# GpSimd takes two mixes and the recurrence's arguments of the second element, and four more bursts of thrown-away products, in a fused RWKV and mixture-of-experts block

## The chip, the cores and the metric

One core of one Trainium2 chip runs the whole program, in one launch. The metric is device time in microseconds (us) for that launch; lower is better. The kernel before takes 950.15 us (median of 3 runs, 943.55 to 954.62).

## What is computed

The input `x` holds 8 elements (sequences) of 512 tokens and 128 channels, in float32. Two residual blocks follow each other, each fed with a layer norm of the stream.

```python
# block 1 (RWKV): time mix, then channel mix
xa = ln(x); xs = shift(xa)                       # shift: one token back
k = (xa*tm_k + xs*(1-tm_k)) @ Wk                 # likewise v with tm_v, Wv
r = sigmoid((xa*tm_r + xs*(1-tm_r)) @ Wr)
wkv = scan over tokens, per channel, with a running maximum pp and sums aa, bb
x = x + (r*wkv) @ Wo
xc = ln(x); xs = shift(xc)
kv = square(relu((xc*cm_k + xs*(1-cm_k)) @ Wck)) @ Wcv
x = x + sigmoid((xc*cm_r + xs*(1-cm_r)) @ Wcr) * kv
# block 2: attention of 16 heads of 8, then the best 2 of 8 experts
q, k, v = h@Wq, h@Wk, h@Wv;  x = x + softmax(q k^T / sqrt(8)) v @ Wo
w, idx = top_k(softmax(ln(x) @ Wg), 2)
x = x + sum over the two of w * (gelu(ln(x)@W1[e]+b1[e]) @ W2[e] + b2[e])
```

The recurrence is turned into three scans along the tokens. A first scan makes the running maximum `PP`; from it come four arguments (the decay `PP_old + w - PP_new`, `k - PP_new`, and `-max(d,0)` and `min(d,0)` of `d = k + u - PP_old`), one exponential takes all four, and two further scans give the sums `BB` and `AA`.

## The kernel before, in words

The layout is channels on the 128 partitions and 512 tokens along the free dimension, one element at a time. The order of the work is written out by hand. Time is cut into turns, and a turn `n` into 32 slots. In turn `n` each engine walks through the slots, and at each slot a table (`HEAD`, `TAIL`, `CORE`, `POST`, one set per engine) says which step is due. In turn `n` the "core" (the attention) belongs to element `n`, the "tail" (the second half of the time mix, the channel mix, the projections for attention) to element `n+1`, the "head" (first norm, mixes, K, V and R, the arguments of the recurrence) to element `n+2`, and "post" (expert routing) to element `n-1`. All engines run in order; they meet at semaphores.

The prologue is what lies before attention is in full flow. It begins in turn -2 at slot 20 with the head of element 0, and goes on in turn -1 with the tail of element 0, in which no engine has attention work until slot 26; there element 0's scores begin (`score`, six slots ahead) and the head of element 1 runs beside them. Turn 0 is the first with all roles but "post".

The steps that matter here, with their lines:

- DVE (VectorE) `head_mixes`, through the helper `mix` (L1434, one scalar_tensor_tensor of 128x512): for each element MK, MV and MR from `D` (the difference of a token and the one before) and `XA`. They stand at slot 26 of the head, behind that slot's row maximum.
- TensorE `head_k`, `head_v`, `head_r` at slots 27, 30 and 31 (L1137, L1143, L1148); each waits for its mix.
- DVE `wkv_args` at slot 29: the maximum scan (L1460), then the decay (L1461) and `DD` (L1463); `wkv_args_2` at slot 30: L1468, L1470 and L1471, then `args_ready`. ScalarE `wkv_exps` at slot 31.5 waits for `args_ready` and takes the exponential of all 4x512 values (L964). Both engines have other work queued behind.
- GpSimd, in its order around there: `head_norm` (21; its Z0 at L737), `head_shift` (22.5; L727), `head_sigmoid` (28; L747), `residual_2` of the tail's element (31.5; L805, four instructions), and in the next turn at slot 0 `side` (L752, waits for the exponentials), `wkv_out` (L761, L762), `side_2` (L755, gives `n2_ready`) and `wkv_sum` (L769, L770).
- DVE in the next turn: `wkv_bb` at 0.5 (L1476, waits for the exponentials), `wkv_aa` at 2 (L1481, waits for `side`), `wkv_n1` at 5 (L1486), the reciprocals (L1493), `wkv_out` at 6.5 (L1500, gives `g_ready`).
- TensorE's tail: `time_mix_out` at slot 7 (with Wo, L1116 through `to_tokens`, waits for `g_ready`), `rows_1` at 10 (transposes, L1110), the channel mix (L1169, L1116, L1184), `rows_2` at 22.5 (L1110), `project_k` and `project_q` at 23 (L1116), the turning of K and Q (L1104), and the scores: `score` (L1240), read by the row maximum `maximum` on DVE (L1557), and later `score_t` (L1256), read by ScalarE's exponential (L1037).
- `keep_clock(name, b)` (L1121 to L1123): TensorE products of 128x128 by 128x128 whose result nobody reads. `WARM` says how many stand at which place: 6 after the first rows of element 0, 12 after its Wo product, 8 after its second rows. Each is two matmul records in the trace.

Each score pair (two heads) fills two banks; for element 0 the first eight pairs alternate between two such pairs of banks, so a pair waits for the row maximum of the pair two before it, and from then on for that of the pair just before it.

Of the kernel before, what the change touches and what calls it, by code (L numbers as in the profile page):

```python
# [31 lines left out]
ALU = mybir.AluOpType  # L32
# [3 lines left out]
P = 128  # L36
# [48 lines left out]
def build(nc, t, out):  # L85
    x = t["L0_attn_x"]
    B, T, C = x.shape
# [30 lines left out]
    with ExitStack() as ctx:  # L118
# [6 lines left out]
        def sig(name, per=1, start=0):  # L125
            return Signal(ctx.enter_context(nc.semaphore(name)), per, start)

        def sem(name):
            return ctx.enter_context(nc.semaphore(name))
# [7 lines left out]
        rows = sb("rows", [NV + E * NF, P])  # L137
        cols = sb("cols", [P, NV + E * NF])
        ident = sb("ident", [P, P])
        half = sb("half", [P, NT])  # L140
        iota = sb("iota", [P, E])
        wdec = sb("wdec", [P, 1])
        wrow = sb("wrow", [P, T])
        col = {n: cols[:, i:i + 1] for i, n in enumerate(VEC)}
# [15 lines left out]
        XA = early([T + 1])  # L160
        D = early([T])
        MK = early([T])
        MV = early([T])
# [180 lines left out]
        h_rstd = sig("h_rstd")  # L344
        zh_ready = sig("zh_ready", NT)
        hd_ready = sig("hd_ready")
        hmix_ready = sig("hmix_ready", 3)
        a_stats = sig("a_stats", 2)
        a_rstd = sig("a_rstd", 2)
        za_ready = sig("za_ready", 2 * NT)  # L350
        d_ready = sig("d_ready")
        mix_ready = sig("mix_ready", 2)
        args_ready = sig("args_ready")
        exps_ready = sig("exps_ready")
        r_ready = sig("r_ready")
# [321 lines left out]
        def _(pool):  # L677
# [63 lines left out]
            def head_shift(b):  # L741
                if b > 0:
                    shift(b, "ZA").then_inc(hd_ready.sem, 1)

            def head_sigmoid(b):
                pool.wait_ge(use(b, "R").taken, use(b, "R").after)
                pool.tensor_scalar(R[:, :], R[:, :], 0.5, 0.5, ALU.mult, ALU.add).then_inc(r_ready.sem, 1)  # L747
# [140 lines left out]
            for b in (1, 3):  # L888
# [27 lines left out]
            plan(9, 27, get, 6, range(8), [G4 + i for i in (6, 7, 8, 9, 9, 10, 11, 12)])  # L916
            plan(10, 12, get, 7, range(8))

            HEAD = {21: (head_norm,), 22.5: (head_shift,), 28: (head_sigmoid,)}
            TAIL = {0: (side, wkv_out, side_2, wkv_sum,), 5: (norm_1, tail_shift,), 8.5: (residual,), 10.5: (square,), 11: (sigmoid,),  # L920
                    19: (norm_2,), 31.5: (residual_2,)}
            CORE = {8: (keep,)}
            POST = {6: (c_norm,), 16: (positions,)}
# [171 lines left out]
        def _(pe):  # L1095
# [20 lines left out]
                    last = pe.matmul(chunk(dst, c), chunk(src, c), w, start=True, stop=True)  # L1116
                return last

            WARM = {('rows', 0): 6, ('wo', 0): 12, ('xc', 0): 8}

            def keep_clock(name, b):  # L1121
                for _ in range(WARM.get((name, b), 0)):
                    pe.matmul(psT[:, 0, 0:P], ident[:, :], ones[:, :], start=True, stop=True)  # L1123

            def head_rows(b):
                if b > 0:
# [4 lines left out]
            def head_k(b):  # L1131
                if b == 0:
                    pe.wait_ge(s_kvr, 16 * 3)
                pe.wait_ge(hmix_ready.sem, hmix_ready.at(b, 1))
                if b > 0:
                    pe.wait_ge(use(b, "K").taken, use(b, "K").before)
                pe.matmul(use(b, "K").bank, sq["L0_attn_Wk"][:, :], MK[:, :], start=True, stop=True).then_inc(use(b, "K").full, 1)  # L1137
                keep_clock("k", b)

            def head_v(b):  # L1140
                pe.wait_ge(hmix_ready.sem, hmix_ready.at(b, 2))
                pe.wait_ge(use(b, "V").taken, use(b, "V").before)
                pe.matmul(use(b, "V").bank, sq["L0_attn_Wv"][:, :], MV[:, :], start=True, stop=True).then_inc(use(b, "V").full, 1)  # L1143

            def head_r(b):
                pe.wait_ge(hmix_ready.sem, hmix_ready.at(b, 3))
                pe.wait_ge(use(b, "R").taken, use(b, "R").before)
                pe.matmul(use(b, "R").bank, sq["L0_attn_Wr"][:, :], MR[:, :], start=True, stop=True).then_inc(use(b, "R").full, 1)  # L1148
                keep_clock("r", b)

            def time_mix_out(b):
                if b == 0:
                    pe.wait_ge(s_sq, N_SQ)
                pe.wait_ge(g_ready.sem, g_ready.at(b, 1))
                pe.wait_ge(use(b, "wo").taken, use(b, "wo").before)
                to_tokens(use(b, "wo").bank, GT, sq["L0_attn_Wo"][:, :]).then_inc(use(b, "wo").full, 1)
                keep_clock("wo", b)
# [6 lines left out]
            def channel_mix_in(f):  # L1164
                def step(b):
                    if f == 0:
                        pe.wait_ge(mix_ready.sem, mix_ready.at(b, 1))
                    pe.wait_ge(use(b, f"kk{f}").taken, use(b, f"kk{f}").before)
                    pe.matmul(use(b, f"kk{f}").bank, chunk(wck, f), MK[:, :], start=True, stop=True).then_inc(use(b, f"kk{f}").full, 1)  # L1169
                return step  # L1170

            def receptance(b):
                pe.wait_ge(mix_ready.sem, mix_ready.at(b, 2))
                pe.wait_ge(use(b, "rr").taken, use(b, "rr").before)
                to_tokens(use(b, "rr").bank, MR, sq["L0_attn_Wcr"][:, :]).then_inc(use(b, "rr").full, 1)

# [213 lines left out]
        def _(dve):  # L1390
# [41 lines left out]
            def mix(dst, name):  # L1432

                return dve.scalar_tensor_tensor(out=dst[:, :], in0=D[:, :], scalar=col[name], in1=XA[:, 0:T],  # L1434
                                                op0=ALU.mult, op1=ALU.add)
# [14 lines left out]
            def head_mixes(b):  # L1450
                if b == 0:
                    shift_first("ZA").then_inc(hd_ready.sem, 1)
                dve.wait_ge(hd_ready.sem, hd_ready.at(b, 1))
                for m, n in ((MK, "L0_attn_tm_k"), (MV, "L0_attn_tm_v"), (MR, "L0_attn_tm_r")):
                    mix(m, n).then_inc(hmix_ready.sem, 1)

            def wkv_args(b):
                dve.wait_ge(use(b, "K").taken, use(b, "K").after)

                own_h.link(dve.tensor_tensor_scan(PP[:, 1:T + 1], wrow[:, :], K[:, :], NEG, ALU.add, ALU.max))  # L1460
                dve.scalar_tensor_tensor(out=EE[:, 0, :], in0=PP[:, 0:T], scalar=wdec[:, 0:1], in1=PP[:, 1:T + 1],  # L1461
                                         op0=ALU.add, op1=ALU.subtract)
                own_h.step(dve.scalar_tensor_tensor(out=DD[:, :], in0=K[:, :], scalar=col["L0_attn_time_first"],  # L1463
                                                    in1=PP[:, 0:T], op0=ALU.add, op1=ALU.subtract))

            def wkv_args_2(b):
                own_h.begin(b, 3)
                dve.tensor_tensor(EE[:, 1, :], K[:, :], PP[:, 1:T + 1], ALU.subtract)  # L1468
                own_h.wait()
                dve.tensor_scalar(EE[:, 2, :], DD[:, :], 0.0, -1.0, ALU.max, ALU.mult)  # L1470
                dve.tensor_scalar(EE[:, 3, :], DD[:, :], 0.0, None, ALU.min).then_inc(args_ready.sem, 1)  # L1471
                own_h.end()
# [41 lines left out]
            def mixes(b):  # L1514
                if b == 0:
                    shift_first("xc").then_inc(d_ready.sem, 1)
                dve.wait_ge(d_ready.sem, d_ready.at(b, 1))
                for m, n in ((MK, "L0_attn_cm_k"), (MR, "L0_attn_cm_r")):
                    mix(m, n).then_inc(mix_ready.sem, 1)

            def stats_2(b):
                own_a.begin(b, 4)
# [243 lines left out]
```

## Time and profile before

| | us |
|---|---|
| median of 3 runs | 950.15 |
| lowest, highest | 943.55, 954.62 |
| the profiled execution, by the clock around it | 947.48 |
| its span in the trace | 945.8 |
| TensorE busy, share of the span | 84% |
| VectorE (DVE) busy | 73% |
| ScalarE (ACT) busy | 63% |
| GpSimd (POOL) busy | 44% |
| mean granted TensorE clock | 0.925 of 2.4 GHz |

The profile is of one execution. PE is a TensorE matmul, PEld its weight load. In a row of the timeline the first number is the start (us from the span's start), the second how long the merged group lasted; in brackets stands how long the engine sat idle before it and what released it. The tiles of the first block lie in one large buffer and appear as `RW`, the four banks used for scores and thrown-away products as `psB`.

### The profile page before, as it was taken

The numbers are of one execution on the slowest core, as the hardware profiler recorded it, in microseconds if no ns is written. First come the engines' busy times: TensorE is split into PE (matmuls) and PEld (weight loads), VectorE is DVE, ScalarE is ACT, GpSimd is POOL, SyncE is SP. The second block draws the span as 40 slices with busy tenths as digits, with TensorE's granted clock in tenths as the row PEclk, the third lists the DMA queues.
The fourth block names the chain that finished last, engine by engine and source line by source line (L and its number), as shares of the span: only waits on it lengthen the run. The fifth ranks groups of instructions, "written<-read, shape, count | busy, mean of one in ns | idle before, by whom it ended". The sixth has DMA issues, their size and how long they took to land.

```text
span 945.8 us, 16011 instructions
## 1 busy us (share of the span) xinstructions
PE 798.1 (84%) x5376; PEld 503.3 (53%) x5376; DVE 688.8 (73%) x1379; ACT 597.2 (63%) x1016; POOL 417.6 (44%) x496
## 2 busy tenths in 40 slices
PE   3668989788899998889989988999898888788792
PEld 1544455335455654345556555655555554358792
DVE  5468768978887788878896889698867566526453
ACT  2124546654887686548876887688768766576461
POOL 6535332545353346554533554355552231223555
PEclk9775789989999999888999999999999999799896
DMA  6601321991522300005232331044223831112243
GB/s 186 196 11 51 116 72 51 338 347 35 182 92 93 102 20 15 15 26 194 92 105 92 113 101 62 7 147 152 87 84 91 330 101 49 43 42 74 71 114 88
DMA packets 101967, 99.02 MB, mean 105 GB/s; under 512 B 7503, under 2 KB 88830, under 8 KB 101886
## 3 DMA queue, kind: packets, MB, share of 16 engines
q1 hardware_dynamic: 97790, 89.60, 29.8%
q0 software_dynamic: 4096, 8.40, 2.8%
q8 instruction: 44, 0.72, 0.3%
q14 instruction: 37, 0.30, 0.1%
HBM read 59.48 MB, written 38.49 MB: 104 GB/s over the span
## 4 chain that ended last, share of the span: by engine, by line
PE 45%; DVE 22%; ACT 18%; issue 8%; POOL 4%; DMA 1%; SPq 1%; DVEq 0%; POOLq 0%; ACTq 0%
PE psV L1268 8%; DVE QA L1557 8%; PE psB L1256 7%; ACT PT L1037 6%; PE psY L1347 5%; PE psA L1116 4%; PE psA L1184 3%; ACT H L1065 3%; PE psB L1240 3%; ACT L1065 3%; PE psA L1337 3%; PE psA L1104 3%; PE psA L1169 2%; PE psB L1337 2%; DVE RW L1493 2%
## 5 line engine op out<-in xcount | busy, mean ns | idle before, releaser
L1557 DVE TENSOR_REDUCE QA<-psB 128x2 f32<-128x1024 f32 x256 | 312.2, 1220 | 123.1 <-PE psB L1240 120.8
L1037 ACT ACTIVATE PT<-psB 128x1024 f32<-128x1024 f32 x256 | 261.9, 1023 | 133.3 <-PE psB L1256 129.6
L1256 PE MATMUL psB<-Q,KT 32*128 32x512 f32 x512 | 132.6, 514 | 35.2 <-ACT PT L1037 21.8
L1240 PE MATMUL psB<-KT,Q 24*128 24x512 f32 x512 | 135.6, 524 | 27.4 <-DVE QA L1557 26.7
L1268 PE MATMUL psV<-PT,VA 128*32 128x512 f32 x1024 | 146.0, 644 | 0.6
L1347 PEld LDWEIGHTS psY<-WB,H 128*128 128x128 f32 x792 | 97.7, 196 | 27.9 <-ACT H L1065 16.8
L857 POOL DMA_INDIRECT YG<-outs,IDX x64 | 65.4, 1021 | 103.4 <-ACT PT L1037 50.6
L1256 PEld LDWEIGHTS psB<-Q,KT 32*128 32x128 f32 x512 | 49.2, 189 | 115.8 <-ACT PT L1037 77.4
L1347 PE MATMUL psY<-WB,H 128*128 128x128 f32 x792 | 108.5, 285 | 0.0
L844 POOL DMA_INDIRECT pairs<-ZM,IDX x64 | 65.0, 1015 | 61.1 <-ACT PT L1037 44.9
L1337 PE MATMUL psA<-MX,WB 128*128 128x128 f32 x536 | 70.3, 282 | 17.7 <-ACT H L1065 17.7
L1240 PEld LDWEIGHTS psB<-KT,Q 24*128 24x128 f32 x512 | 50.7, 192 | 52.6 <-DVE QA L1557 35.5
L1065 ACT ACTIVATE H<-psA,WB 128x128 f32<-128x128 f32 x268 | 74.0, 377 | 6.9 <-PE psA L1337 6.7
L1337 PEld LDWEIGHTS psA<-MX,WB 128*128 128x128 f32 x536 | 64.6, 195 | 22.4 <-issue 17.5
L792 POOL TENSOR_TENSOR RW<-RW 128x512 f32<-128x512 f32 x32 | 33.1, 1040 | 58.7 <-ACT RW L973 58.7
L1104 PEld LDWEIGHTS psA<-ident,QA 128*128 128x128 f32 x256 | 29.7, 147 | 40.2 <-issue 38.2
L1065 ACT ACTIVATE H<-psB,WB 128x128 f32<-128x128 f32 x128 | 34.2, 398 | 25.3 <-PE psB L1337 25.3
L1104 PE MATMUL psA<-ident,QA 128*128 128x128 f32 x256 | 43.2, 294 | 0.6 <-DVE QA L1546 0.6
L1029 ACT ACTIVATE Q<-psA 128x512 fp32r<-128x512 f32 x32 | 19.1, 597 | 37.8 <-PE psA L1104 37.8
L1670 DVE TENSOR_TENSOR YT<-psY,WB 128x384 f32<-128x384 f32 (+1 forms) x34 | 18.3, 540 | 32.9 <-PE psY L1347 32.9
L1268 PEld LDWEIGHTS psV<-PT,VA 128*32 128x32 f32 x1024 | 20.9, 111 | 34.3 <-issue 34.0
L1683 DVE COPY WB<-RW 128x1156 f32 x38 | 29.2, 773 | 13.5 <-DVE YT L1670 9.5
(200 smaller groups left out, 1396.1 us busy)
## 6 DMA issues: line engine op xcount, KB each, us to landing
WB<-w_rows SPq DMA_DIRECT2D x61, 578.0 KB, 5.0
pairs<-XT SPq DMA_DIRECT2D x2, 5120.0 KB, 18.3
outs<-XT SPq DMA_DIRECT2D x2, 5120.0 KB, 33.5
XT<-pairs SPq DMA_DIRECT2D x99, 64.0 KB
outs<-YT SPq DMA_DIRECT2D x99, 64.0 KB
w_rows<-WB SPq DMA_DIRECT2D x8, 578.0 KB, 3.2
RW<-w_rows SPq DMA_DIRECT2D x8, 578.0 KB, 11.6
RW<-in_L_attn_x_dram SPq DMA_DIRECT2D x8, 256.0 KB, 3.0
```

The lines of the kernel that those rows point to most:

```text
L844: pool.indirect_dma_start(XS[GROUP_OF[b] % 2], bass.IndirectOffsetOnAxis(IDX[:, b % 6, k, c:c + 1], 0), ZM[:, b % 2, c, :], None).then_inc ...
L857: pool.indirect_dma_start(YG[:, b % 2, c, k, :], None, YS[group % 2], bass.IndirectOffsetOnAxis(IDX[:, b % 6, k, c:c + 1], 0)).then_inc(ga ...
L1037: act.activation(PT[:, (c % 2) * G + j:(c % 2) * G + j + 2, :], psT, ACT.Exp, scale=SCALE).then_inc(t_taken.sem, 1)
L1065: last = act.activation(H1[:, n % 4, f, :], use(n, "h").bank[:, f * TW:(f + 1) * TW], ACT.Gelu_apprx_tanh, bias=WB[:, ring(n), B1 + f:B1 + ...
L1104: last = pe.transpose(chunk(dst, c), src[:, c, :], ident[:, :])
L1116: last = pe.matmul(chunk(dst, c), chunk(src, c), w, start=True, stop=True)
L1240: pe.matmul(dst[:, h, :], chunk(Q1[r, g, :], c), KT[r, g, :], start=True, stop=True).then_inc(s_full.sem, 1)
L1256: pe.matmul(psT[:, h, :], chunk(KT[r, g, :], c), Q2[r, g % 2, :], start=True, stop=True).then_inc(t_full.sem, 1)
L1268: last = pe.matmul(psV[r, :], VA[:, c, g * G + j, :], PT[:, (c % 2) * G + j, :], start=(c == 0), stop=(c == NT - 1))
L1337: last = pe.matmul(u.bank[:, f * TW:(f + 1) * TW], WB[:, ring(n), f * P:(f + 1) * P], MX[:, window(n) % 2, i, :], start=True, stop=True)
L1347: last = pe.matmul(chunk(psY, i), H1[:, n % 4, f, :], WB[:, ring(n), W2 + f * P:W2 + (f + 1) * P], start=(f == 0), stop=(f == NF - 1))
L1557: dve.tensor_reduce(QA[:, c, g * G + j:g * G + j + 2, RM], plain(b, i), AX_X, ALU.max).then_inc(s_taken.sem, 1)
```

## The change

For element 1 alone (`b == 1`), GpSimd makes MV and MR (each a scaling by a column and an addition) and all the arguments of the recurrence after the maximum scan. DVE keeps MK and the scan. The semaphores of the mixes are split so that each has one producer. `cr_on_pool` is false for every element, so `tail_mix` does nothing. TensorE gets 20 thrown-away products before the Wo product of element 0 (behind a wait for `n2_ready`), 20 after its channel mix, 4 after the rows of element 1 and 4 after the K product of element 1; all of them now write to `psV`.

```diff
+        def vr_on_pool(b):
+            return b == 1
+
+        args_on_pool = vr_on_pool
...
+            def scaled(dst, name, by):
+                pool.tensor_scalar(dst[:, :], D[:, :], col[name], None, ALU.mult).then_inc(by, 1)
+
+            def mix(dst):
+                return pool.tensor_tensor(dst[:, :], dst[:, :], XA[:, 0:T], ALU.add)
+
+            def head_mixes(b):
+                if vr_on_pool(b):
+                    pool.wait_ge(hd_ready.sem, hd_ready.at(b, 1))
+                    scaled(MV, "L0_attn_tm_v", vmix_scaled)
+                    scaled(MR, "L0_attn_tm_r", rmix_scaled)
+                    pool.wait_ge(vmix_scaled, b)
+                    mix(MV).then_inc(vmix_ready.sem, 1)
+                    pool.wait_ge(rmix_scaled, b)
+                    mix(MR).then_inc(rmix_ready.sem, 1)
...
+            def wkv_args(b):
+                if args_on_pool(b):
+                    pool.wait_ge(dve_h, b * 3 + 2)
+                    pool.tensor_tensor(DD[:, :], K[:, :], PP[:, 0:T], ALU.subtract).then_inc(dd_made, 1)
+                    pool.tensor_tensor(EE[:, 0, :], PP[:, 0:T], PP[:, 1:T + 1], ALU.subtract).then_inc(decay_made, 1)
+                    pool.wait_ge(dd_made, 1)
+                    pool.tensor_scalar(DD[:, :], DD[:, :], col["L0_attn_time_first"], None, ALU.add).then_inc(dve_h, 1)
+                    pool.wait_ge(decay_made, 1)
+                    pool.tensor_scalar(EE[:, 0, :], EE[:, 0, :], wdec[:, 0:1], None, ALU.add)
+                    pool.tensor_tensor(EE[:, 1, :], K[:, :], PP[:, 1:T + 1], ALU.subtract)
+                    pool.wait_ge(dve_h, b * 3 + 3)
+                    pool.tensor_scalar(EE[:, 2, :], DD[:, :], 0.0, -1.0, ALU.max, ALU.mult)
+                    pool.tensor_scalar(EE[:, 3, :], DD[:, :], 0.0, None, ALU.min).then_inc(args_ready.sem, 1)
...
-            HEAD = {21: (head_norm,), 22.5: (head_shift,), 28: (head_sigmoid,)}
+            HEAD = {21: (head_norm,), 22.5: (head_shift, head_mixes,), 27.5: (wkv_args,), 28: (head_sigmoid,)}
...
-            WARM = {('rows', 0): 6, ('wo', 0): 12, ('xc', 0): 8}
+            WARM = {('rows', 0): 6, ('scans', 0): 20, ('wo', 0): 12, ('xc', 0): 8, ('kv', 0): 20, ('rows', 1): 4, ('k', 1): 4}
...
-                    pe.matmul(psT[:, 0, 0:P], ident[:, :], ones[:, :], start=True, stop=True)
+                    pe.matmul(psV[:, 0:P], ident[:, :], ones[:, :], start=True, stop=True)
...
             def time_mix_out(b):
                 if b == 0:
                     pe.wait_ge(s_sq, N_SQ)
+                if b == 0:
+                    pe.wait_ge(n2_ready.sem, n2_ready.at(b, 1))
+                    keep_clock("scans", b)
                 pe.wait_ge(g_ready.sem, g_ready.at(b, 1))
...
-                for m, n in ((MK, "L0_attn_tm_k"), (MV, "L0_attn_tm_v"), (MR, "L0_attn_tm_r")):
-                    mix(m, n).then_inc(hmix_ready.sem, 1)
+                mix(MK, "L0_attn_tm_k").then_inc(kmix_ready.sem, 1)
+                if not vr_on_pool(b):
+                    mix(MV, "L0_attn_tm_v").then_inc(vmix_ready.sem, 1)
+                    mix(MR, "L0_attn_tm_r").then_inc(rmix_ready.sem, 1)
...
                 own_h.link(dve.tensor_tensor_scan(PP[:, 1:T + 1], wrow[:, :], K[:, :], NEG, ALU.add, ALU.max))
+                if args_on_pool(b):
+                    return
...
             def wkv_args_2(b):
+                if args_on_pool(b):
+                    return
```

## Rows read from the trace of the kernel before

**Rows 1.** The page: TensorE's busy time, and its granted clock in 40 slices

```profile
PE 798.1 (84%) x5376; PEld 503.3 (53%) x5376; DVE 688.8 (73%) x1379; ACT 597.2 (63%) x1016; POOL 417.6 (44%) x496
...
PEclk9775789989999999888999999999999999799896
```

**Rows 2.** Busy time by stretch: start:end, length, PE PEld DVE ACT POOL, granted clock, DMA

```profile
36.00:37.00 1.00, 1.00 (x10) 1.00 (x9) 0.54 (x3) 0.00 (x0) 0.42 (x1) 0.88 0.90 272
53.00:54.00 1.00, 0.40 (x2) 0.36 (x2) 0.89 (x4) 0.00 (x0) 0.83 (x3) 0.66 0.00 0
60.00:61.00 1.00, 0.44 (x4) 0.19 (x3) 0.86 (x3) 0.97 (x3) 1.00 (x2) 0.93 0.00 0
...
67.00:77.00 10.00, 9.27 (x23) 4.48 (x24) 9.96 (x13) 3.26 (x4) 2.23 (x4) 0.50 0.00 0
...
81.00:101.00 20.00, 17.64 (x80) 10.50 (x80) 16.25 (x25) 8.24 (x10) 6.33 (x5) 0.50 0.37 115
```

**Rows 3.** Timeline, 24 to 38 us: the end of element 0's recurrence and its Wo product

```profile
25.52 1.71 POOL L755 TENSOR_TENSOR RW<-RW 128x512 f32<-128x512 f32 x1
...
30.81 2.05 PE L1116 MATMUL psA<-L_attn_Wo,RW 128*128 128x128 f32 x8 [15.68 <-DVE RW L1500]
...
32.65 4.56 PE L1123 MATMUL psB<-ones,ident 128*128 128x128 f32 x24
```

**Rows 4.** Timeline, 37 to 49 us: the same forms at the full clock

```profile
37.80 1.95 PE L1123 MATMUL psB<-ones,ident 128*128 128x128 f32 x16
...
44.07 1.13 PE L1116 MATMUL psA<-L_attn_Wcr,RW 128*128 128x128 f32 x8
...
45.03 3.74 PE L1184 MATMUL psA<-wcv,RW 128*128 128x128 f32 x32
```

**Rows 5.** Timeline, 53 to 62 us: element 0's rows, K and Q

```profile
53.60 1.15 PE L1110 MATMUL psA<-ident,ZA 128*128 128x128 f32 x4 [4.83 <-DVE ZA L1429]
...
55.62 2.08 PE L1116 MATMUL psA<-L_ffn_Wk,HT 128*128 128x128 f32 x8 [0.87 <-ACT HT L944]
...
57.49 1.91 PE L1116 MATMUL psA<-L_ffn_Wq,HT 128*128 128x128 f32 x8
...
60.13 0.56 DVE L1546 TENSOR_TENSOR QA<-psA,QA 128x384 f32<-128x384 f32 x1 [1.08 <-ACT QA L997]
```

**Rows 6.** Timeline, 62 to 80 us: element 1's head beside element 0's first scores

```profile
63.05 1.04 POOL L727 TENSOR_TENSOR RW<-RW 128x512 f32<-128x512 f32 x1 [1.52 <-ACT RW L944]
...
63.26 0.50 PE L1240 MATMUL psB<-KT,Q 24*128 24x512 f32 x2
...
64.13 2.08 DVE L1434 SCALAR_TENSOR_TENSOR RW<-RW,cols 128x512 f32<-128x512 f32 x3
...
66.12 3.48 DVE L1557 TENSOR_REDUCE QA<-psB 128x2 f32<-128x1024 f32 x3
...
69.52 1.22 DVE L1460 TENSOR_TENSOR_SCAN RW<-wrow,RW 128x512 f32<-128x512 f32 x1
...
75.43 1.90 ACT L964 ACTIVATE RW<-RW 128x2048 f32<-128x2048 f32 x1
...
77.37 1.23 DVE L1476 TENSOR_TENSOR_SCAN RW<-RW 128x512 f32<-128x512 f32 x1 [0.27 <-ACT RW L964]
...
79.17 1.26 POOL L752 TENSOR_TENSOR RW<-RW 128x512 f32<-128x512 f32 x1
```

**Rows 7.** GpSimd's instructions grouped by line and form: count, busy us, mean ns

```profile
L805 POOL TENSOR_SCALAR Z<-X,mvA,rsA 128x128 f32<-128x128 f32 x32 | 29.1, 917 | 0.0
L737 POOL TENSOR_SCALAR RW<-RW,mvH,rsH 128x128 f32<-128x128 f32 x32 | 26.3, 830 | 0.9
...
L814 POOL TENSOR_SCALAR Z1b<-Z 128x512 f32<-128x512 f32 x8 | 12.1, 1511 | 0.6
...
L747 POOL TENSOR_SCALAR RW<-RW 128x512 f32<-128x512 f32 x8 | 5.0, 626 | 58.2 <-ACT RW L960 58.1
...
L714 POOL TENSOR_SCALAR rsC<-mvC 128x4 f32<-128x4 f32 x8 | 1.9, 236 | 5.7 <-DVE mvC L1424 5.6
```

More of the change, by code:

```diff
@@ L346, in build @@
         hd_ready = sig("hd_ready")
-        hmix_ready = sig("hmix_ready", 3)
+        kmix_ready, vmix_ready, rmix_ready = sig("kmix_ready"), sig("vmix_ready"), sig("rmix_ready")
         a_stats = sig("a_stats", 2)
@@ L351, in build, with cr_on_pool @@
         d_ready = sig("d_ready")
-        mix_ready = sig("mix_ready", 2)
+        ckmix_ready, crmix_ready = sig("ckmix_ready"), sig("crmix_ready")
+        vmix_scaled, rmix_scaled, crmix_scaled = sem("vmix_scaled"), sem("rmix_scaled"), sem("crmix_scaled")
+        def vr_on_pool(b):
+            return b == 1
+        args_on_pool = vr_on_pool
+        dd_made, decay_made = sem("dd_made"), sem("decay_made")
+        def cr_on_pool(b):
+            return False
         args_ready = sig("args_ready")
@@ L743, in head_shift, with tail_mix @@
                     shift(b, "ZA").then_inc(hd_ready.sem, 1)
+            def scaled(dst, name, by):
[11 more added lines that the diff above has]
+                    mix(MR).then_inc(rmix_ready.sem, 1)
+            def tail_mix(b):
+                if cr_on_pool(b):
+                    pool.wait_ge(d_ready.sem, d_ready.at(b, 1))
+                    scaled(MR, "L0_attn_cm_r", crmix_scaled)
+                    pool.wait_ge(crmix_scaled, b)
+                    mix(MR).then_inc(crmix_ready.sem, 1)
+            def wkv_args(b):
[11 more added lines that the diff above has]
+                    pool.tensor_scalar(EE[:, 3, :], DD[:, :], 0.0, None, ALU.min).then_inc(args_ready.sem, 1)
             def head_sigmoid(b):
@@ L917, in _ @@
             plan(10, 12, get, 7, range(8))
-            HEAD = {21: (head_norm,), 22.5: (head_shift,), 28: (head_sigmoid,)}
-            TAIL = {0: (side, wkv_out, side_2, wkv_sum,), 5: (norm_1, tail_shift,), 8.5: (residual,), 10.5: (square,), 11: (sigmoid,),
+            HEAD = {21: (head_norm,), 22.5: (head_shift, head_mixes,), 27.5: (wkv_args,), 28: (head_sigmoid,)}
+            TAIL = {0: (side, wkv_out, side_2, wkv_sum,), 5: (norm_1, tail_shift, tail_mix,), 8.5: (residual,), 10.5: (square,), 11: (sigmoid,),
                     19: (norm_2,), 31.5: (residual_2,)}
@@ L1133, in head_k @@
                     pe.wait_ge(s_kvr, 16 * 3)
-                pe.wait_ge(hmix_ready.sem, hmix_ready.at(b, 1))
+                pe.wait_ge(kmix_ready.sem, kmix_ready.at(b, 1))
                 if b > 0:
@@ L1140, in head_v @@
             def head_v(b):
-                pe.wait_ge(hmix_ready.sem, hmix_ready.at(b, 2))
+                pe.wait_ge(vmix_ready.sem, vmix_ready.at(b, 1))
                 pe.wait_ge(use(b, "V").taken, use(b, "V").before)
@@ L1145, in head_r @@
             def head_r(b):
-                pe.wait_ge(hmix_ready.sem, hmix_ready.at(b, 3))
+                pe.wait_ge(rmix_ready.sem, rmix_ready.at(b, 1))
                 pe.wait_ge(use(b, "R").taken, use(b, "R").before)
@@ L1166, in step @@
                     if f == 0:
-                        pe.wait_ge(mix_ready.sem, mix_ready.at(b, 1))
+                        pe.wait_ge(ckmix_ready.sem, ckmix_ready.at(b, 1))
                     pe.wait_ge(use(b, f"kk{f}").taken, use(b, f"kk{f}").before)
@@ L1172, in receptance @@
             def receptance(b):
-                pe.wait_ge(mix_ready.sem, mix_ready.at(b, 2))
+                pe.wait_ge(crmix_ready.sem, crmix_ready.at(b, 1))
                 pe.wait_ge(use(b, "rr").taken, use(b, "rr").before)
@@ L1517, in mixes @@
                 dve.wait_ge(d_ready.sem, d_ready.at(b, 1))
-                for m, n in ((MK, "L0_attn_cm_k"), (MR, "L0_attn_cm_r")):
-                    mix(m, n).then_inc(mix_ready.sem, 1)
+                mix(MK, "L0_attn_cm_k").then_inc(ckmix_ready.sem, 1)
+                if not cr_on_pool(b):
+                    mix(MR, "L0_attn_cm_r").then_inc(crmix_ready.sem, 1)
             def stats_2(b):
```

## The prediction, made before the changed kernel was run

> **What bounds the kernel now.** I read the page first. TensorE is busy 84% of the span, and its granted clock has its lowest digits in the first five slices [rows 1]. So over the whole run TensorE is the fullest engine, but the change touches only the first 82 us, and what it is worth must be read there. Second I read busy time in short stretches for the clock. It is at its lower level (1.2 GHz) before 36 us, rises in the 37th microsecond, falls in the 54th after TensorE had nothing to do from 48.8 to 53.6, rises again at 60, is low from 67 to 77 and low throughout 81 to 101, where TensorE is busy 17.6 of 20 us and DVE 16.3 [rows 2]. Third I followed the timeline. Up to 62 us the prologue is one chain with one element in it: each engine waits for the one before, so an added or saved microsecond counts in full. From 62 us two chains share the in-order engines: element 0's scores and row maxima, and element 1's head [rows 6]. They meet in DVE's queue: the scan at 77.37 waits for ScalarE's exponential, and the following row maxima stand behind it [rows 6]. DVE had been idle 0.27 us there, so it is the second chain that ends last. Behind that, turns of about 100 us follow with no fixed date in them; a shift at 77 us is a shift at the end. I count it so.
>
> **Part 1, 20 products ahead of the Wo product.** They start when L755 ends, at 25.52 + 1.71 = 27.2 us [rows 3]. The 12 thrown-away products at 32.65 took 4.56 us [rows 3], with the clock risen at 36.24 (0.88 in that microsecond [rows 2]); at the full clock 8 took 1.95, so 0.244 each [rows 4]. The last 0.97 us held 4, the first 3.59 held 8: 0.45 each at the lower clock. TensorE had worked 5.4 us before that rise (from 30.81) and 4.5 before the one at 60.14 (from 55.62) [rows 2, 3, 5]. So 10 to 12 products run slow and the rest fast: 6.9 to 7.3 us, an end near 34.35. But `g_ready` comes at 30.8: the real product, ready then, stands behind the thrown-away ones for 3.5 us. It then takes 1.13 us [rows 4] rather than 2.05 [rows 3], which gives 0.9 back, and the rows behind it gain 0.2. Net **+2.4 us**. Bounds: +1.5 if the clock rises at once after 30 us, +5 if all 20 run slow (8.9 us). I take the middle, since both rises seen lie close together.
>
> **Part 2, 20 products after the channel mix.** The last real product ends at 48.8 [rows 4]; 20 at 0.244 are 4.9 us, an end at 53.65, and the rows start at 53.60 [rows 5]. They fill the idle stretch and cost nothing. In it the clock fell; if it stays, K saves 0.95 and Q 0.8 (1.13 each at the full clock), and the rows, whose end DVE sets, some 0.15 [rows 4, 5]. QA's split at 60.13 waits for Q, so it and all behind come 1.9 us earlier. **-1.9 us**; bounds -2.1 and 0 (the clock falls anyway).
>
> **Part 3, 4 + 4 products and the two mixes.** Each four cost 1.0 us at full clock. The first four stand right ahead of element 0's first score, which is ready then: the first score, its row maximum, and hence the K mix behind that maximum in DVE's queue lose 0.75 us. With V and R gone, DVE needs 0.75 us for mixes and not 2.08 [rows 6]. That would bring three row maxima and then the scan 1.35 us forward; but the second four stand ahead of the third score, and DVE would idle for it. Walking the slots with 1.22 us per maximum and 0.5 per score pair [rows 6], the scan ends at 70.1, against 70.74 before. So of the 1.9 us gained, 1.3 are given back: parts 2 and 3 together **-0.6 us** (bounds -2.0 and +1.5). MV is ready some 4.5 us after the shift (two scalings of 1.51 and an addition), and V's product stands behind four further scores on TensorE; so I cost the mixes on GpSimd, idle there before, at nothing; if that cover goes, V and R come late, and neither is on the path before 79 us.
>
> **Part 4, the arguments on GpSimd.** On DVE, from the scan's end at 70.74 to the exponential at 75.43 are 4.7 us, with one row maximum between [rows 6]. On GpSimd seven instructions come one after another. Three subtractions of 128x512: 1.04 each as L727 [rows 6], together 3.1 (L752's 1.26 would make 3.8). Three one-operation tensor_scalars: nearest is L814, one operation on 128x512, 1.51 each, 4.5 [rows 7]. One with two operations (max, mult): L737 does two on 128 columns in 0.83, of which 0.24 is there for 4 columns too (L714); the rest times four is 2.4, so 2.6 [rows 7]. With 0.1 for each of three waits the sum is 10.5 us, **+5.8 us**. The bounds are wide. Below: L747 does mult and add on 128x512 in 0.63 [rows 7]; with 0.63 for all four the part takes 5.9, +1.2. Above: two operands come from a column, and L805 (both from columns) would give 4 x 0.92 = 3.7 for the max-mult and about 3.2 each for the two column additions; with subtractions at 1.26, the minimum at 1.51 and the waits that is 15.7, +11. I take L814 as the row nearest in form.
> Here the Trainium skill speaks for the change. GPSIMD Engine Reference, Engine selection, says that one-input elementwise work on GpSimd goes at about line rate and only two-input work at half VectorE's. L747 agrees (0.63 us) and L814 doesn't (1.51 for as many elements) [rows 7]. By the rule the part would cost +1.2.
>
> What is queued behind: ScalarE's `wkv_exps` blocks the copies of K and Q that follow; DVE's scan at 77.37 blocks row maxima 7 and 8, without which the first transposed scores can't start; TensorE then idles and restarts at the lower clock, as it did before from 81 [rows 2]. On GpSimd R's sigmoid, L805's four instructions (3.7 us) and `side` (79.17) all slide by the same time [rows 6, 7]; `wkv_aa` follows two steps behind and I find it just met.
>
> **Sum.** +2.4 - 0.6 + 5.8 = +7.6 us. On the profiled execution, 947.5, that is 955.1. This execution lies 2.7 us below the median of the runs shown, so on the median it would be 957.8; I say 955. About 1% (9.5 us) is what a measurement of this kernel can tell from no change, so this is no measurable change, on the slow side.
>
> **Rivals.**
> *GpSimd's scalar instructions run at L747's rate.* For it: two operations in 0.63. Against: L814. Sum 2.4 - 0.6 + 1.2 = +3.0: 950.5. This is also what the skill's sentence above would give.
> *The argument chain is far dearer.* Operands from columns cost as in L805 [rows 7], 15.7 us in all, so the exponential starts 11 us late: 2.4 - 0.6 + 11 = +12.8, 960 us, slower than the bound. It decides once the seven instructions take over 12.7 us. For it: both rows with column operands are the slowest per element. Against: they do two operations each, these additions one.
> *The clock gives more than the chain takes.* If the added products keep the clock up from 67 through 101, TensorE's 17.6 busy microseconds in 81 to 101 shrink to some 10 (as 2.05 us of the Wo product against 1.13 [rows 3, 4]), and DVE's 16.3 bound the stretch: -3.7 [rows 2]. With the cheap GpSimd case the sum is -0.7: 947. If the pattern of falls later in the run, which the page's digits 7 and 8 show [rows 1], moves for the better as well, some 7 us more, 940. Against: no product is added behind 66 us, and the late arguments open a new idle stretch.
>
> **How the numbers follow.** Forecast (+4 to +10): 0.45. Cheap GpSimd: 0.2. Dear chain: 0.17. Clock: 0.18, half of it beyond 1%. The forecast's own edge over 1% adds 0.06 to slower. So faster 0.11, same 0.66, slower 0.23. The range that leaves two in ten out goes from 944 (clock case in part) to 964 (dear chain, on the median).
>
> **What would show it.** Right: thrown-away products until about 34 us and Wo's product behind them; the clock full from 53 to 66; K and Q's products near 1.1 us each; first score near 63.5, shifted by part 1; seven GpSimd instructions of 10.5 us together between scan and exponential; L1476 waiting some 5 us for ScalarE; TensorE idle before the first transposed scores. Wrong: GpSimd's tensor_scalars at 0.63, Wo's product starting before 32, or the clock high between 81 and 101.

## The result: slower by 1.26%, and the profile after

The changed kernel takes 961.92 us (median of 5 runs, 959.46 to 969.50) against 951.01 us (5 runs) before: ratio 1.0126, 95% interval 1.0086 to 1.0167. Measured a second time beside other kernels it came to 1.0115 (1.0072 to 1.0158). In microseconds that is 11 to 12 more; both intervals exclude no change, and neither excludes a loss under 1%. The forecast was 955, so +7.6 on the profiled execution, with a range up to 964.

The page of the kernel after shows almost nothing of it: TensorE's busy time grew by 14 us, from 798.1 [rows 1], and the mean clock fell from 0.925 to 0.921.

```profile
PE 812.1 (85%) x5472; PEld 516.9 (54%) x5472; DVE 685.8 (71%) x1372; ACT 597.3 (62%) x1016; POOL 434.0 (45%) x507
...
PEclk9796597789999999897999999999999999789996
```

The timeline of the kernel after, 24 to 38 us, is where the first difference stands (start, length, engine, line; L1171 is `keep_clock`, L1164 `to_tokens`, L1557 gives `g_ready`):

```profile
28.03 7.54 PE L1171 MATMUL psV<-ones,ident 128*128 128x128 f32 x40 [12.24 <-POOL RW L803]
...
30.68 0.69 DVE L1557 TENSOR_TENSOR RW<-RW 128x512 f32<-128x512 f32 x1 [0.65 <-POOL RW L818]
...
35.41 1.06 PE L1164 MATMUL psA<-L_attn_Wo,RW 128*128 128x128 f32 x8
```

The operand of the Wo product is there at 31.37, and the product starts at 35.41. It is short now, 1.06 us against 2.05 [rows 3], but four microseconds late.

The same timeline from 52 to 72 us (L1158 are the transposed rows, L1164 first K then Q, L1604 the split of Q that was at 60.13 [rows 5], L1615 the row maximum, L1185 element 1's K product):

```profile
52.21 4.63 PE L1171 MATMUL psV<-ones,ident 128*128 128x128 f32 x40
...
57.20 1.00 PE L1158 MATMUL psA<-ident,ZA 128*128 128x128 f32 x4 [0.36 <-DVE ZA L1480]
...
59.08 1.16 PE L1164 MATMUL psA<-L_ffn_Wk,HT 128*128 128x128 f32 x8 [0.87 <-ACT HT L992]
...
60.07 1.06 PE L1164 MATMUL psA<-L_ffn_Wq,HT 128*128 128x128 f32 x8
...
62.11 0.56 DVE L1604 TENSOR_TENSOR QA<-psA,QA 128x384 f32<-128x384 f32 x1 [0.52 <-ACT QA L1045]
...
63.98 1.06 PE L1171 MATMUL psV<-ones,ident 128*128 128x128 f32 x8
...
67.62 1.61 PE L1185 MATMUL psA<-RW,L_attn_Wk 128*128 128x512 f32 x2 [1.14 <-DVE RW L1485]
...
69.02 1.92 PE L1171 MATMUL psV<-ones,ident 128*128 128x128 f32 x8
...
71.73 2.35 DVE L1615 TENSOR_REDUCE QA<-psB 128x2 f32<-128x1024 f32 x2 [3.04 <-PE psB L1291]
```

The second burst does what it should: TensorE idles 0.36 us ahead of the rows and not 4.83 [rows 5], and K and Q take 1.16 and 1.06 us. But the last four thrown-away products take 1.92 us, since the clock has fallen (at 68.12), and DVE stands 3.04 us without a score pair. The stretches of the clock say the same (columns as in [rows 2]); the third row holds 7 us in which TensorE did nothing:

```profile
53.00:57.00 4.00, 3.84 (x35) 3.65 (x33) 2.40 (x12) 0.00 (x0) 1.46 (x3) 1.00 0.25 68
68.00:69.00 1.00, 1.00 (x2) 0.34 (x1) 0.69 (x1) 0.00 (x0) 1.00 (x1) 0.56 0.00 0
...
82.00:89.00 7.00, 0.00 (x0) 0.00 (x0) 1.70 (x2) 2.39 (x2) 7.00 (x6) 0.50 0.00 0
89.00:109.00 20.00, 16.85 (x74) 10.58 (x78) 15.70 (x19) 7.32 (x9) 8.85 (x8) 0.50 0.31 94
```

The 20 low-clock microseconds from 81 to 101 [rows 2] are there again, from 89 to 109. What made the 7 idle ones is the argument chain; the timeline from 74 us, to be read against [rows 6]:

```profile
74.00 1.21 DVE L1513 TENSOR_TENSOR_SCAN RW<-wrow,RW 128x512 f32<-128x512 f32 x1
...
75.29 1.27 POOL L782 TENSOR_TENSOR RW<-RW 128x512 f32<-128x512 f32 x1 [3.40 <-DVE RW L1513]
76.52 1.04 POOL L783 TENSOR_TENSOR RW<-RW 128x512 f32<-128x512 f32 x1
...
77.53 1.72 POOL L785 TENSOR_SCALAR RW<-RW,cols 128x512 f32<-128x512 f32 x1
...
79.23 1.57 POOL L787 TENSOR_SCALAR RW<-RW,wdec 128x512 f32<-128x512 f32 x1
...
80.77 1.08 POOL L788 TENSOR_TENSOR RW<-RW 128x512 f32<-128x512 f32 x1
81.92 1.94 POOL L790 TENSOR_SCALAR RW<-RW 128x512 f32<-128x512 f32 x1
83.83 1.50 POOL L791 TENSOR_SCALAR RW<-RW 128x512 f32<-128x512 f32 x1
...
85.36 1.91 ACT L1012 ACTIVATE RW<-RW 128x2048 f32<-128x2048 f32 x1 [6.88 <-POOL RW L791]
...
87.31 1.22 DVE L1533 TENSOR_TENSOR_SCAN RW<-RW 128x512 f32<-128x512 f32 x1 [7.48 <-ACT RW L1012]
...
89.79 0.79 PE L1291 MATMUL psB<-KT,Q 24*128 24x512 f32 x2 [9.81 <-DVE QA L1615]
```

Seven instructions run one behind another on GpSimd. ScalarE waits 6.88 us for the last, DVE 7.48 us for ScalarE, and TensorE 9.81 us for the row maximum queued behind that scan. Before, the scan had waited 0.27.

**The sum along the chain.** I measured each kernel from one fixed point, the start of the product that gives `g_ready` (30.02 before, 30.68 after), because the executions differ by up to 1 us ahead of it. "Y" is the sum behind the Wo product (L1506 before), "max 1" the first row maximum, "scan" the maximum scan (L1460), "exp" the exponential of the arguments (L964), "BB" the scan of BB (L1476). All are differences of starts in the timelines, except that the fourth column runs from the scan's end, taken as 1.22 us behind its start. What is missing between the columns and "in all" is the scan itself and the exponential with its hand-over (1.22 and 1.94). Each row is one profiled execution; the two of the changed kernel agree to 0.07 us.

| kernel | to Y | Y to max 1 | max 1 to scan | scan's end to exp | to BB in all | ratio |
|---|---|---|---|---|---|---|
| before | 2.95 | 29.82 | 6.73 | 4.69 | 47.35 | 1 |
| after | 5.89 | 28.96 | 8.47 | 10.14 | 56.63 | 1.0126 |
| after, again | 5.95 | 28.97 | 8.41 | 10.16 | 56.65 | 1.0115 |
| e1 arguments back on DVE | 5.81 | 28.96 | 8.48 | 4.31 | 51.13 | 1.0025 |
| e2 only the arguments | 2.95 | 29.81 | 6.73 | 10.03 | 52.68 | 1.0089 |
| e3 no burst ahead of Wo | 2.95 | 28.95 | 6.88 | 10.15 | 52.09 | 1.0077 |
| e5 mult-add forms | 5.32 | 28.95 | 6.87 | 8.29 | 52.59 | 1.0063 |
| e9 no 4 + 4 | 5.06 | 28.19 | 7.38 | 10.32 | 54.11 | 1.0072 |
| e12 burst of 8 ahead of Wo | 2.93 | 28.96 | 8.53 | 10.15 | 53.73 | 1.0061 |
| e13 as e5, mult-min forms | 5.58 | 28.95 | 8.53 | 8.72 | 54.93 | (one run) |
| e7 only the 20 behind the channel mix | 2.95 | 28.19 | 7.10 | 4.70 | 46.09 | 0.9997 |
| e8 only the mixes | 2.95 | 30.00 | 5.86 | 5.27 | 47.24 | 1.0006 |
| e10 both of these | 2.95 | 28.19 | 6.21 | 5.27 | 45.78 | 1.0035 |
| e11 and arguments divided | 2.94 | 28.18 | 6.21 | 5.28 | 45.77 | 1.0001 |

So the change costs 9.3 us up to the scan of BB: +2.9 ahead of Wo, -0.9 up to the first maximum, +1.7 up to the maximum scan, +5.5 for the arguments.

### The profile page after: what moved, and what is told of

It reads as the page before. It is cut to its first block, busy times and chain, and to the rows that moved or that the text cites. A ratio compares the mean times of both kernels' runs of the same rounds, so it can differ in the third digit from the quotient of the medians.

```text
span 960.2 us, 16209 instructions
## 1 busy us (share of the span) xinstructions
PE 812.1 (85%) x5472; PEld 516.9 (54%) x5472; DVE 685.8 (71%) x1372; ACT 597.3 (62%) x1016; POOL 434.0 (45%) x507
## 4 chain that ended last, share of the span: by engine, by line
PE 46%; DVE 20%; ACT 19%; issue 7%; POOL 5%; DMA 1%; SPq 1%; DVEq 0%; POOLq 0%; ACTq 0%
PE psV L1319 8%; PE psB L1307 7%; DVE QA L1615 7%; ACT PT L1085 6%; PE psY L1398 5%; ACT H L1113 4%; PE psA L1235 4%; PE psA L1164 3%; PE psB L1291 3%; PE psA L1388 3%; ACT L1113 3%; PE psA L1152 3%; PE psA L1220 2%; PE psB L1388 2%; ACT L1085 2%
## 5 line engine op out<-in xcount | busy, mean ns | idle before, releaser
L1615 DVE TENSOR_REDUCE QA<-psB 128x2 f32<-128x1024 f32 x256 | 312.1, 1220 | 129.8 <-PE psB L1291 127.5
L1077 ACT ACTIVATE Q<-psA 128x512 fp32r<-128x512 f32 x32 | 19.1, 597 | 40.7 <-PE psA L1152 40.7
## 6 DMA issues: line engine op xcount, KB each, us to landing
pairs<-XT SPq DMA_DIRECT2D x2, 5120.0 KB, 19.1
RW<-w_rows SPq DMA_DIRECT2D x8, 578.0 KB, 11.2
```

The costliest lines, as they stand in the source:

```text
L1615: dve.tensor_reduce(QA[:, c, g * G + j:g * G + j + 2, RM], plain(b, i), AX_X, ALU.max).then_inc(s_taken.sem, 1)
```

## The experiments

All ratios are to the kernel before, run beside it on the same chip. They are not the quotients of the medians: for the changed kernel of the first measurement that quotient is 1.0115 (ratio 1.0126), for the second 1.0143 (1.0115), and for e3 1.0121 (1.0077); for the others the two differ by at most 0.0021. All versions have the split semaphores and write their thrown-away products to `psV`; e7 and e8, which have both, lose nothing that can be measured, so neither carries the loss.

### The arguments of the recurrence: e1 and e2

e1 puts only the arguments back:

```diff
-        args_on_pool = vr_on_pool
+        def args_on_pool(b):
+            return False
```

> The changed kernel with the recurrence's arguments of element 1 back on DVE; the mixes on GpSimd and all the thrown-away products stay. Theory A (the argument chain carries most of the loss): the time from the end of the maximum scan to the exponential of element 1 falls from 10.1 us to about 4.7, the scan of BB starts some 5.5 us earlier than in the changed kernel, and the whole is 5 to 6 us faster than the changed kernel, so about 1.005 to 1.008 of the kernel before. Rival B (the thrown-away products carry it, or a clock pattern later in the run): it stays within 2 us of the changed kernel, near 1.012.

Measured: 952.49 us, ratio 1.0025 (0.9981 to 1.0070). The step takes 4.31 us in place of 10.14, and BB's scan comes 5.5 us earlier. Theory A holds on the chain, and rival B's 1.012 is out. Against the changed kernel the ratio fell by 0.9 to 1.0 points, some 9 us and so more than the 5 to 6 forecast (A had 1.005 to 1.008), though each interval is some 8 us wide.

e2 is the other side, the kernel before with this part alone (`WARM` as before, `vr_on_pool` false, `args_on_pool` true for element 1).

> The kernel before with the arguments of element 1 on GpSimd and nothing else of the change (mixes on DVE, products as before). Theory A: the exponential starts 5.5 us later than before and the loss arrives at the end undiminished, ratio 1.005 to 1.008. Rival B: the wait is absorbed in turn 0, ratio 1.000 to 1.002. Rival C: it grows on the way, because TensorE idles for over 5 us before the first transposed scores and the clock stays low longer: above 1.010.

Measured: 959.94 us, ratio 1.0089 (1.0053 to 1.0126). The columns ahead of the arguments are those of the kernel before to 0.01 us, the arguments take 10.03, and DVE's scan waits 5.79 us:

```profile
82.95 1.23 DVE L1532 TENSOR_TENSOR_SCAN RW<-RW 128x512 f32<-128x512 f32 x1 [5.79 <-ACT RW L1014]
```

5.3 us on the chain, 8.5 at the end, interval 5.0 to 12.0. Rival B (absorbed in turn 0) is out. Between A and C the interval doesn't decide. This one part carries more than half of the loss.

### Why GpSimd needs 10 us: e5 and e13

e5 keeps the changed kernel and writes four of GpSimd's instructions in the form that L747 of the kernel before has:

```diff
-pool.tensor_scalar(dst[:, :], D[:, :], col[name], None, ALU.mult)
+pool.tensor_scalar(dst[:, :], D[:, :], col[name], 0.0, ALU.mult, ALU.add)
-pool.tensor_scalar(DD[:, :], DD[:, :], col["L0_attn_time_first"], None, ALU.add)
+pool.tensor_scalar(DD[:, :], DD[:, :], 1.0, col["L0_attn_time_first"], ALU.mult, ALU.add)
```

and the decay's addition likewise.

> The changed kernel with GpSimd's two scalings written as (times column, plus 0) and the two column additions as (times 1, plus column), the form of L747 of the kernel before. Theory A (the cost follows the pair of operations, and mult-add alone is fast): each of the four takes about 0.63 us in place of 1.55 to 1.72, the argument part falls from 10.1 to about 8.1 us and the whole is about 2 us faster than the changed kernel. Rival B (a column as operand or two general operations set the price): each takes 2.4 to 3.2 us and the argument part grows to 12 us or more.

Measured: 957.10 us, ratio 1.0063 (1.0030 to 1.0096). The timeline of e5 shows 0.69 us where the changed kernel needs 1.72 and 1.57:

```profile
74.79 0.69 POOL L785 TENSOR_SCALAR RW<-RW,cols 128x512 f32<-128x512 f32 x1
75.47 0.69 POOL L787 TENSOR_SCALAR RW<-RW,wdec 128x512 f32<-128x512 f32 x1
```

The step fell from 10.14 to 8.29 us. Of the two scalings one took 0.69 us and the other 1.13, where the changed kernel has 1.57 and 1.56. Theory A holds, B falls: a column as operand is not what costs. BB's scan came 4.0 us earlier, more than this step gives. The rest is not what the edit aims at: 0.57 us ahead of Wo, and 1.60 up to the maximum scan, since the clock fell at 79.86 us and not at 68.12.

e13 adds the last two, as (times -1, minimum with 0) and (times 1, minimum with 0).

> As e5, and GpSimd's last two argument instructions written as (times -1, minimum with 0) and (times 1, minimum with 0). Theory A (only multiply then add has a short form): they take some 1.9 us each, so the second even gets dearer than the 1.50 of a lone minimum. Rival B (any pair that begins with a multiplication is short): 0.6 to 0.7 us each.

Measured in one run (957.11 us, and the kernel before at a median of 952.16):

```profile
78.94 1.93 POOL L790 TENSOR_SCALAR RW<-RW 128x512 f32<-128x512 f32 x1
80.86 1.91 POOL L791 TENSOR_SCALAR RW<-RW 128x512 f32<-128x512 f32 x1
```

Theory A again: a pair that begins with a multiplication is not short, multiply then add is. The lone minimum at 1.50 even became 1.91.

### The bursts of thrown-away products: e3, e12, e7 and e9

e3 takes away the 20 ahead of Wo and their wait:

```diff
-                if b == 0:
-                    pe.wait_ge(n2_ready.sem, n2_ready.at(b, 1))
-                    keep_clock("scans", b)
```

> The changed kernel without the 20 products ahead of element 0's Wo product (and without the wait for n2_ready). Theory A: the Wo product starts when g_ready comes, some 4 us earlier, runs at the lower clock, and everything from there is about 2.9 us earlier: 1.008 to 1.011 of the kernel before. Rival B: the higher clock that they bring pays for their time; the ratio stays at 1.012 or rises.

Measured: 962.02 us, ratio 1.0077 (1.0043 to 1.0111). On the chain it is as expected, 2.95 us to Y and not 5.89; the step from the first maximum to the scan came down as well, since the clock fell later, at 77.16 us:

```profile
63.97 1.12 PE L1185 MATMUL psA<-RW,L_attn_Wk 128*128 128x512 f32 x2 [1.14 <-DVE RW L1482]
64.94 1.05 PE L1171 MATMUL psV<-ones,ident 128*128 128x128 f32 x8
```

BB's scan is 4.5 us earlier than in the changed kernel, so on the chain B is out: the higher clock doesn't pay for the 20. At the end it isn't settled. The ratio lies just under A's 1.008 to 1.011, its interval overlaps that of the changed kernel, and the medians (962.02 against 950.53) give 1.0121, which is B's value.

e12 has 8 there in place of 20 (`('scans', 0): 8`).

> The changed kernel with 8 products in place of 20 ahead of element 0's Wo product. Theory A (only what is left over when g_ready comes costs): 8 at 0.45 us are 3.6 us, as long as the wait, the Wo product starts within 0.3 us of g_ready, and all behind is 2.5 to 3.2 us earlier than in the changed kernel: 1.007 to 1.009. Rival B: the burst only pays if it is long enough to bring the clock up before Wo; with 8 the Wo product runs at the lower clock and the gain over the changed kernel is under 2 us.

Measured: ratio 1.0061 (1.0034 to 1.0088).

```profile
27.94 3.75 PE L1171 MATMUL psV<-ones,ident 128*128 128x128 f32 x16 [12.25 <-POOL RW L803]
...
31.49 1.93 PE L1164 MATMUL psA<-L_attn_Wo,RW 128*128 128x128 f32 x8
```

The eight end 0.4 us behind the operand (31.29), Wo starts 0.2 us behind it at the lower clock, and Y is where it is without any (2.93 and 2.95). So up to Y they cost and bring nothing, and the gain of 2.9 us over the changed kernel on the chain is A's; the ratio is just under A's 1.007. They are not shown to be harmless further on: BB's scan comes 1.64 us later than in e3, which has none, because the clock fell at 64.70 us and not at 77.16, and the step from the first maximum took 8.53. Whether the eight moved that fall, one execution of each can't say.

e7 is the kernel before with only the 20 behind the channel mix (`WARM` gets `('kv', 0): 20` and nothing else).

> The kernel before with only the 20 products after element 0's channel mix added (writing, as all thrown-away products of this variant, to psV). Theory A: the clock stays full from 53 to 60 us, K and Q take 1.1 us each, the first score pair comes 1.6 to 1.9 us earlier than in the kernel before, and the whole gains 1 to 2 us: 0.998 to 1.000, which may not be told from 1. Rival B: the clock falls all the same or falls later where it costs more; the ratio is 1.002 or more.

Measured: 954.25 us, ratio 0.9997 (0.9972 to 1.0022). The first row maximum comes 1.63 us earlier, of which 1.26 are left at BB's scan, because the step behind it grew by 0.37. A gain of that size can't be told from none by the timing; the loss of rival B (1.002 or more) is nearly excluded by the interval, though the medians give 1.0018.

e9 is the changed kernel without the 4 + 4 (`('rows', 1)` and `('k', 1)` taken out of `WARM`).

> The changed kernel without the 4 + 4 products beside element 1's head. Theory A: the first score pair comes 1.0 us earlier and the third does not stand behind 1 to 1.9 us of thrown-away products, so the scan ends 2.0 to 2.5 us earlier against the rest of the chain, and the whole is some 2 us faster than the changed kernel of this call. Rival B: without them the clock falls before the K product or V and R run at the lower clock, and the gain is under 0.5 us.

Measured: ratio 1.0072 (1.0036 to 1.0108), beside 1.0115 for the changed kernel. The first maximum gains 0.77 us and the scan behind it 1.0, together just short of A's 2.0 to 2.5; another 0.9 came from the burst ahead of Wo, which took 6.7 us here and 7.6 there without any edit. A piece of B came too: the clock fell at 65.69 us, just as K's product began, and that took the longest of all:

```profile
65.58 1.99 PE L1185 MATMUL psA<-RW,L_attn_Wk 128*128 128x512 f32 x2 [1.35 <-DVE RW L1485]
```

In e3 and e5, which have the four, it took 1.12, and the clock stayed up to 77.16 and 79.86 us. In the five other profiled executions with the four (after, again, e1, e12, e13) it fell between 64.7 and 68.4, during K's product, as here. So the four did not keep it up in most cases, and whether they pay hangs on where the clock falls in that execution.

### The mixes, and the best of the parts: e8, e10, e11

e8 is the kernel before with only MV and MR of element 1 on GpSimd (`vr_on_pool` as in the change, `args_on_pool` false, `WARM` as before).

> The kernel before with only MV and MR of element 1 on GpSimd. Theory A: DVE comes to its second to fourth row maxima 1.3 us earlier, V and R arrive in time, the scan ends up to 1.3 us earlier and the whole gains about 1 us: 0.998 to 1.000. Rival B: the row maxima then wait for TensorE's score pairs, and V's product waits for MV, so nothing is gained: 1.000 to 1.002.

Measured: 954.21 us, ratio 1.0006 (0.9978 to 1.0034). The scan comes 0.87 us earlier behind the first maximum, and 0.58 of it is lost again ahead of the exponential, where V's product waits for MV and DVE's own instructions, beside GpSimd's, are slower (the decay 1.57 us and not 0.75). BB's scan gains 0.11 us: rival B, on the chain and by the ratio, though the interval doesn't exclude A. The same in e10, the two harmless parts together:

> The kernel before with the two parts that did no harm alone: the 20 products after element 0's channel mix, and MV and MR of element 1 on GpSimd. Theory A (the chain adds up): the scan of BB starts at about 75.5, 1.5 to 2 us earlier than in the kernel before, and the whole is at 0.997 to 0.999. Rival B: the two share one gain (with the products TensorE is early and DVE waits, or the clock falls at another place), and it is 1.000 or more.

```profile
62.66 3.67 POOL L759 TENSOR_SCALAR RW<-RW,cols 128x512 f32<-128x512 f32 x2
...
66.30 3.40 POOL L762 TENSOR_TENSOR RW<-RW 128x512 f32<-128x512 f32 x2
...
67.61 2.07 PE L1193 MATMUL psA<-RW,L_attn_Wv 128*128 128x512 f32 x2 [0.51 <-POOL RW L762]
```

Measured: 955.67 us, ratio 1.0035 (0.9999 to 1.0071). The chain is 1.57 us shorter than before, as A says; the time is not shown to be, and rival B's ratio came though not its reason. I can't explain the difference.

e11 divides the arguments too: GpSimd makes the decay and k minus the maximum, in three instructions, DVE the other two, and ScalarE waits for both:

```diff
+                    pool.tensor_tensor(EE[:, 0, :], PP[:, 0:T], PP[:, 1:T + 1], ALU.subtract).then_inc(decay_made, 1)
+                    pool.tensor_tensor(EE[:, 1, :], K[:, :], PP[:, 1:T + 1], ALU.subtract)
+                    pool.wait_ge(decay_made, 1)
+                    pool.tensor_scalar(EE[:, 0, :], EE[:, 0, :], 1.0, wdec[:, 0:1], ALU.mult, ALU.add).then_inc(dd_made, 1)
```

> As e10, and element 1's arguments divided: GpSimd makes the decay (a subtraction, and the addition as times 1 plus column) and k minus the maximum, 3.0 us in all; DVE makes the other two in three instructions beside it, and the exponential waits for both. Theory A: from the end of the scan to the exponential it takes 3.2 to 4.5 us against 4.7 in the kernel before and 10.1 in the changed one, and the whole is no slower than e10, 0.996 to 0.999. Rival B: any use of GpSimd in this place costs, because both engines read K and the maxima at once and slow each other: 5 us or more, and 1.001 or above.

Measured: 953.00 us, ratio 1.0001 (0.9968 to 1.0035). The step takes 5.28 us, which is in B's range (5 us or more), and as long as in e10, where GpSimd makes no arguments: so B's reason isn't what held it. The ratio lies between A's and B's, and the interval holds both. The chain of waits of e11 from 66 us on says what did (start, length, what):

```profile
66.23 1.24 POOL RW L760
...
67.51 2.07 PE psA L1187 x2
69.58 0.72 PE psB L1284
70.31 2.00 PE psA L1192 x2
72.31 0.87 PE psA L1148 x4
...
73.20 0.03 ACT Q L1062
...
73.69 1.91 ACT RW L1008
```

The arguments aren't in it. MV comes from GpSimd, then V's and R's products at the lower clock, Q's transposes, and ScalarE's copy of Q, which stands ahead of the exponential in its queue. No version was found that beats the kernel before.

The changed kernel once more, as a control:

> The changed kernel once more, unaltered, so that it is measured on the same chip and against the same runs of the kernel before as the next ones. If its 5 first runs stand for it: 1.010 to 1.015. If they were a high draw: 1.007 to 1.010.

Measured: 966.15 us (6 runs), ratio 1.0115, in the first of the two ranges.

## Why the prediction was right, and where it was short

The mechanism was right in the main: a longer argument chain on GpSimd stands in front of DVE's scan and of the row maxima queued behind it, and a burst of products stands in front of the product that it is meant to speed up. The direction was right, and the measured time lies in the range. Its middle was 7 us low. It said "no measurable change, on the slow side", with 1% as the border; the loss of 1.26 and 1.15% is measurable, and whether it is over 1% the intervals leave open. That it lies inside is partly luck: the upper bound of 964 had been set by the dear chain, which didn't come, and 962 was reached by other ways, part 3 and what grew beyond the chain. Term by term:

- **Part 1**, +2.4: measured +2.94. The burst took 7.54 us and not 7.1; TensorE had worked 5.95 us when the clock rose, more than the 4.5 and 5.4 of the two rises seen before. It varies from run to run: in e9 the clock rose 4.2 us after the burst began, and the burst took 6.7.
- **Part 2**, -1.9: measured -1.63 alone (e7).
- **Part 3**, together with part 2 forecast at -0.6: measured +0.9 in the changed kernel (28.96 + 8.47 against 29.82 + 6.73). This is the term that failed. I had priced the second four products at the full clock, 1.0 us; it fell during the K product before them (1.61 us and not 1.12), and they took 1.92. With the clock still up the same code gave 6.88 (e3), which would have made the sum -0.7. I had taken the clock as kept by the bursts and gave the case that it falls inside the step no price of its own, only the bound of +1.5.
- **Part 4**, +5.8: measured +5.45. L814 was the right row for the one-operation instructions (1.50 to 1.72), and the reckoning for the pair, 2.6 us, was high (1.94).
- **The cover**: I had written that V's and R's products are not on the path before 79 us. In the kernel before they were: DVE's last argument was done at 74.58, and the exponential started at 75.43 [rows 6], when ScalarE had copied Q, behind R's product and Q's transposes (timeline of the kernel before, 62 to 80 us):

```profile
71.97 2.08 PE L1148 MATMUL psA<-RW,L_attn_Wr 128*128 128x512 f32 x2
...
74.16 0.42 DVE L1471 TENSOR_SCALAR RW<-RW 128x512 f32<-128x512 f32 x1
...
74.94 0.60 ACT L1018 ACTIVATE Q<-psA 128x512 fp32r<-128x512 f32 x1 [0.25 <-PE psA L1104]
```

So DVE's part had 0.85 us to spare, and making the arguments sooner could not have brought the exponential forward; e11 shows that chain bare.
- **Sum on the chain**: +7.6 forecast, +9.3 measured. The prediction took a shift at 77 us as a shift at the end. e10's trace bears this out for most of the way and not to the end: its row maxima are 1.1 us ahead of those before from 85 to 430 us and 0.9 up to 650, then between 0.7 ahead and 1.2 behind, and the span ends 0.1 us ahead.
- **Beyond the chain**: the two profiled executions differ by 14.4 us, not 9.3. Measured by the row maxima from the span's start, the changed kernel is 10.5 us behind at 101 us (0.7 of it from ahead of the fixed point), 11.2 at 162, 15.3 at 240 and 14.4 at the end. That growth isn't an effect of the change that can be shown: e7, whose chain is shorter than before, has a profiled execution of 959.43 us, 12 us above the one shown of before, and also falls behind in those stretches, at a lower clock. The execution shown of before was a good draw, 3.5 us under its median. The windows of 160 to 260 us, before, after and e7, one behind another:

```profile
160.00:260.00 100.00, 84.60 (x513) 43.11 (x513) 84.42 (x166) 60.64 (x87) 43.29 (x50) 0.95 0.68 214
```

```profile
160.00:260.00 100.00, 84.47 (x486) 42.88 (x484) 81.80 (x164) 54.39 (x71) 45.19 (x51) 0.88 0.59 182
```

```profile
160.00:260.00 100.00, 85.67 (x483) 44.79 (x476) 80.73 (x162) 53.30 (x70) 44.25 (x50) 0.85 0.67 208
```

TensorE's busy time is the same, its clock and the number of instructions done are lower. Whether a variant moves the odds of such a draw stays open: what the ratio adds, in us of 950, less what the chain adds is between -1.4 and +4.9 us over the kernels of the table, +1.4 on average, and each interval is some 2 to 4 us wide on either side. By the medians e3 would have +6.8.

Of the rivals, the dear chain (12.7 us and more) didn't come: 10.1. Cheap scalar instructions didn't either, and this bears on the rule that the prediction weighed. The Trainium skill, GPSIMD Engine Reference, Engine selection, has one-input work on GpSimd at about line rate. Measured on 128x512 values: multiply then add 0.62 to 0.69 us (1.13 for one scaling of e5), a single operation 1.50 to 1.72 (2.12 for one scaling of e9 and of e10), another pair 1.91 to 1.94. The Trainium skill's sentence fits the first only. The clock rival didn't come in the changed kernel: 89 to 109 us was as low as 81 to 101 had been.

Two slips of the prediction changed no term. Its chances for the rivals give 0.09 for faster and 0.68 for the same, where it says 0.11 and 0.66. And the clock of the kernel before was not low all the way up to 36 us: it was at its upper level from 12.4 to 19.1, and low from 19.2 to 36.2.

## What to carry to other kernels

Work moved to an idle engine is paid on the path if the next step waits for all of it: before moving, add up the instructions one behind another, each in its own form, and look at what is queued behind the waiter. A burst of thrown-away products should end by the time its successor can start, reckoned at the lower clock; the longer one here cost more on the chain than the clock returned. And where the clock decides, one profile is a draw: compare chains from a fixed point inside each trace, and totals only over many runs.

## What the runs showed that I had not expected

On GpSimd the operations, and not whether an operand is a column, set the price of the tensor_scalars tried here: at 128x512, 0.69 us for times 1, plus a column (e5), against 1.57 to 1.72 for plus a column alone, and 1.91 for times 1, minimum with 0 against 1.50 for the minimum alone (e13).

GpSimd's instructions grew where DVE worked on the same operands: the two additions of the mixes took 3.40 us in e10 and 2.48 in e5 and in the changed kernel, the two scalings 3.67 in e10 and 3.11 in the changed kernel. That DVE's instructions beside them were the cause is argued from the timeline alone.

The clock can stay at its lower level with TensorE busy most of the time (16.85 of 20 us from 89 to 109), and can fall in a stretch without a long gap: in the changed kernel TensorE's longest idle time from 52.2 us on was 1.14 us, and at 68.12 the clock fell.
